# Transposed tiles in four PSUM banks, router sums in two others, and a new order of statistics around a feed-forward stage

### Which function is being tuned?

```python
x = x + _L0_xattn_ref(_layernorm(x), ctx_4096, Wq, Wk, Wv, Wo)      # 32 heads, 4 KV heads, keys = context + x
x = x + _L0_ffn_ref(_layernorm(x), ...)
x = x + _L1_xattn_ref(_layernorm(x), ctx_4096, ...)                 # 32 heads, 8 KV heads, keys = context
x = x + _L1_ffn_ref(_layernorm(x), ...)                             # 1792 wide, gated

# the first feed-forward
logits = xf @ W_router.T                                            # 8 experts
probs = softmax(logits);  topk_p, topk_i = top_k(probs, 2);  topk_p = topk_p / sum(topk_p)
w = sum(one_hot(topk_i, 8) * topk_p[..., None], axis=1)
h = einsum('td,erd->ter', xf, lora_A)                               # rank 16
out = x @ W_base.T + b_base + einsum('ter,eor,te->to', h, lora_B, w) * 2.0
```

### Which lines change?

The stage-1 tiles go in turn to banks 2, 3, 0 and 1, and the router sums to banks 6 and 7. For that TensorE waits for the last addition of the first attention (a0.wo_added) before the first router sum instead of before the base product, and for the last copy of the router sums (f0_rl_out) before the base product. VectorE does the low part of the router weights ahead of the statistics of sequence 2, and the low part of sequence 1 and the normalisation of sequence 2 ahead of the statistics of sequence 3. ScalarE copies the router weights and the tiles of sequence 1 earlier. In the second attention the last two tiles are transposed, copied and subtracted behind key step 2 instead of key step 1, on all three engines.

```diff
--- before.py
+++ after.py
@@ -174,7 +174,7 @@
         psKV = [psQ[0], psQ[1], psO, psW]
 
         psLN = [[bank[n] for n in tiles] for tiles in
-                ((2, 3, 2, 3, 2, 3, 2, 3), (2, 3, 2, 3, 2, 3, 2, 3), (2, 3, 0, 1, 2, 3, 2, 3), (5, 6, 1, 3, 5, 6, 5, 6))]
+                ((2, 3, 2, 3, 2, 3, 2, 3), (2, 3, 0, 1, 2, 3, 0, 1), (2, 3, 0, 1, 2, 3, 2, 3), (5, 6, 1, 3, 5, 6, 5, 6))]
 
         def ln_before(q, tt):
 
@@ -914,18 +914,18 @@
 
             act.wait_ge(a0.pv, STEPS)
             ln_std(1, 0)
+            act.activation(rlw[:, 0, :], rl_raw[:], ACT.Copy).then_inc(f0_hi, 1)
             ln_std(1, 1)
             ln_hi(1, 0)
-            act.activation(rlw[:, 0, :], rl_raw[:], ACT.Copy).then_inc(f0_hi, 1)
+            ln_hi(1, 1)
             ln_std(1, 2)
-            ln_hi(1, 1)
             ln_std(1, 3)
             for tt in range(NT):
                 if tt == 2:
                     ln_hi(1, 2)
                     ln_hi(1, 3)
                 act.wait_ge(f0_rl, tt + 1)
-                act.activation(rl_out[:, tt, :], psS[tt % 2][:, 0:E_ + P], ACT.Copy).then_inc(f0_rl_out, 1)
+                act.activation(rl_out[:, tt, :], bank[6 + tt % 2][:, 0:E_ + P], ACT.Copy).then_inc(f0_rl_out, 1)
                 if tt == 2:
                     act.wait_ge(f0_in, 32)
                     act.activation(wb[:, 0, :], wb_raw, ACT.Copy).then_inc(f0_hi, 1)
@@ -988,7 +988,7 @@
 
                 for t in range(UNROLL):
                     step(0, t)
-                    if t == 1:
+                    if t == 2:
                         ln_hi(2, 3)
                 with act.Fori(1, STEPS1 // UNROLL) as i:
                     for k in range(UNROLL):
@@ -1220,10 +1220,12 @@
                         ln_apply(1, b - 1)
                     if b == 2:
                         ln_lo(1, 0)
+                        f0_weights(0)
+                    if b == 3:
+                        ln_lo(1, 1)
+                        ln_apply(1, 2)
                     if b >= 0:
                         ln_stats(1, b)
-                    if b == 2:
-                        f0_weights(0)
 
             def f0_weights(n):
 
@@ -1232,8 +1234,6 @@
                 dve.tensor_tensor(dst[:, 1, :], src, dst[:, 0, :], ALU.subtract).then_inc(f0_split, 1)
 
             attention()
-            ln_apply(1, 2)
-            ln_lo(1, 1)
             ln_apply(1, 3)
             ln_lo(1, 2)
             ln_lo(1, 3)
@@ -1616,7 +1616,7 @@
                 if tt >= 2:
                     pe.wait_ge(f0_rl_out, tt - 1)
                 for d in range(DT):
-                    last = product(psS[tt % 2][:, 0:CW], pair(xnT_hi, xnT_lo, d, slice(tt * P, (tt + 1) * P)),
+                    last = product(bank[6 + tt % 2][:, 0:CW], pair(xnT_hi, xnT_lo, d, slice(tt * P, (tt + 1) * P)),
                                    hl(rlw_wide, slice(d * w, d * w + CW)), d == 0, d == DT - 1)
                 last.then_inc(f0_rl, 1)
 
@@ -1624,6 +1624,7 @@
 
 
             pe.wait_ge(f0_split, 1)
+            pe.wait_ge(a0.wo_added, 2 * STEPS)
             router_lora(0)
             router_lora(1)
             ln_T(1, 2)
@@ -1646,7 +1647,7 @@
             pe.wait_ge(f0_split, 3)
             pe.wait_ge(bias_rows, 64)
             pe.wait_ge(ones_done, 3)
-            pe.wait_ge(a0.wo_added, 2 * STEPS)
+            pe.wait_ge(f0_rl_out, NT)
             for tt in range(4):
                 base(tt)
             for tt in range(NT):
@@ -1757,8 +1758,8 @@
 
                 for t in range(UNROLL):
                     step(0, t)
-                    if t < 2:
-                        ln_T(2, t + 2)
+                    if t in (0, 2):
+                        ln_T(2, 2 + t // 2)
                 with pe.Fori(1, STEPS1 // UNROLL) as i:
                     for k in range(UNROLL):
                         step(i, k)
```

### Where does the old version spend its time?

The page is one execution under the profiler, slowest core; times in us unless marked ns, Lnnn a source line. Parts: engine busy times, 40 slices in busy tenths (PEclk is TensorE's granted clock), DMA queues, the critical chain, the costliest instruction groups (busy, mean ns, idle before and its releaser), DMA issues.

```text
span 1397.5 us, 25140 instructions
## 1 busy us (share of the span) xinstructions
PE 1348.6 (97%) x7480; PEld 1176.1 (84%) x7480; DVE 863.3 (62%) x1826; ACT 708.7 (51%) x1929; POOL 506.2 (36%) x797
## 2 busy tenths in 40 slices
PE   6989999999999999999999798999999989999998
PEld 6888888888888888888888687999999967888886
DVE  6445666666666666666666767777777785345333
ACT  5556544545545444544545316676676654333332
POOL 2104545445554444554453105555555310001001
PEclk9999999999999999999999999999999999999999
DMA  6684001210112100211000204222222012332331
GB/s 221 239 243 138 31 23 36 73 35 30 30 32 86 32 15 30 68 52 38 23 0 1 76 1 133 79 70 68 79 79 83 15 61 70 107 94 91 101 102 68
DMA packets 79910, 99.68 MB, mean 71 GB/s; under 512 B 15410, under 2 KB 46194, under 8 KB 79732
## 3 DMA queue, kind: packets, MB, share of 16 engines
q1 hardware_dynamic: 79860, 99.05, 22.7%
HBM read 82.18 MB, written 16.84 MB: 71 GB/s over the span
## 4 chain that ended last, share of the span: by engine, by line
PE 90%; DVE 4%; DMA 2%; ACT 2%; SPq 1%; issue 1%; POOL 0%; POOLq 0%; ACTq 0%; DVEq 0%
PE bank L1437 26%; PE bank L1439 26%; PE bank L1438 26%; PE bank L1549 6%; PE bank L1583 1%; PE bank L1584 1%; PE bank L1702 1%; DMA vscr<-arena 1%; PE bank L1476 1%; DVE xn L1107 1%; DVE xnT_lo L1114 1%; DVE arena L1076 1%; PE bank L1695 1%; DMA kscr<-arena 0%; DMA prob<-wk 0%
## 5 line engine op out<-in xcount | busy, mean ns | idle before, releaser
L1437 PE MATMUL bank<-arena 128*128 128x320 f32 (+2 forms) x952 | 344.4, 362 | 6.8 <-DVE arena L1389 3.0
L1439 PE MATMUL bank<-arena 128*128 128x320 f32 (+2 forms) x952 | 338.8, 356 | 0.0
L1438 PE MATMUL bank<-arena 128*128 128x320 f32 (+2 forms) x952 | 337.7, 355 | 0.0
L1175 DVE TENSOR_REDUCE negmax<-bank 128x1 f32<-128x320 f32 x256 | 125.6, 491 | 215.7 <-PE bank L1439 215.7
L888 ACT ACTIVATE arena<-bank 128x384 fp32r<-128x384 f32 x256 | 125.7, 491 | 239.6 <-PE bank L1549 239.2
L1437 PEld LDWEIGHTS bank<-arena 128*128 128x128 f32 x952 | 180.2, 189 | 41.0 <-issue 7.8
L1437 PE MATMUL bank<-xnT_hi,arena 128*128 128x512 f32 x512 | 211.2, 413 | 2.9 <-DVE xnT_lo L1114 2.9
L1438 PEld LDWEIGHTS bank<-arena 128*128 128x128 f32 x952 | 180.4, 190 | 32.2
L1439 PE MATMUL bank<-xnT_lo,arena 128*128 128x512 f32 x512 | 201.3, 393 | 0.0
L1438 PE MATMUL bank<-xnT_hi,arena 128*128 128x512 f32 x512 | 201.0, 393 | 0.0
L1439 PEld LDWEIGHTS bank<-arena 128*128 128x128 f32 x952 | 180.0, 189 | 23.6
(11 more groups left out here) (150 smaller groups left out, 2437.1 us busy)
## 6 DMA issues: line engine op xcount, KB each, us to landing
wo_raw<-wo SPq DMA_DIRECT2D x24, 512.0 KB, 3.6
wq_raw<-wq SPq DMA_DIRECT2D x32, 256.0 KB, 2.6
wq_raw<-wq1T SPq DMA_DIRECT2D x32, 256.0 KB, 2.6
prob<-gateT SPq DMA_DIRECT2D x28, 256.0 KB, 2.9
prob<-upT SPq DMA_DIRECT2D x28, 256.0 KB, 3.4
wo_raw<-downT SPq DMA_DIRECT2D x28, 256.0 KB, 2.6
vscr<-arena SPq DMA_DIRECT2D x24, 256.0 KB, 3.2
arena<-kscr SPq DMA_DIRECT2D x24, 256.0 KB, 3.2
```

Source lines behind the costliest of these rows:

```text
L1175: dve.tensor_reduce(negmax[:, r, 0:1], psS[u % 2][:, 0:keys], AX, ALU.max, negate=True).then_inc(a.negmax, 1)
L1437: pe.matmul(dst, wT[0], mv_[0], start=first, stop=False)
L1438: pe.matmul(dst, wT[1], mv_[0], start=False, stop=False)
L1439: return pe.matmul(dst, wT[0], mv_[1], start=False, stop=last)
```

### How long did it take before?

| what | value |
|---|---|
| median of 3 runs | 1397.7 us |
| lowest | 1396.41 us |
| the profiled execution's own time | 1399.58 us |
| its span in the trace | 1397.5 us |
| TensorE matmul (PE) busy | 1348.6 us, 97% of the span |
| VectorE (DVE) busy | 863.3 us, 62% |
| ScalarE (ACT) busy | 708.7 us, 51% |
| GpSimd (POOL) busy | 506.2 us, 36% |
| chain that ended last, share of PE | 90% |
| mean granted TensorE clock | 0.991 |

### What was predicted before the run?

TensorE, 97% busy, was taken as the bound, so only its gaps around the first feed-forward could move the end. Minus 0.5 (router), plus 0.6 (key step), clock zero: no visible change, 1397.8 us, range 1394.8 to 1400.8.

### Faster or slower?

New time over old: 1.0018, so close to no change.

| | before | after |
|---|---|---|
| median, 20 runs each | 1397.73 us | 1399.97 us |
| lowest | 1393.95 us | 1397.2 us |
| highest | 2484.58 us | 1402.07 us |
| profiled execution, its own time | 1399.58 us | 1400.98 us |
| its span | 1397.5 us | 1398.9 us |

The ratio is 1.0018 with a 95% interval of 1.0011 to 1.0026: the kernel became slower by 0.18%, about 2.5 us (1.5 to 3.6). That is far within 2%, but not nothing. One early run of the kernel before, of 2484.58 us, is a disturbed one and is left out of the ratio.

A forecast was written before the change was run, and what follows sets the result against it.

The forecast's parts named there:

- The first router sum would start 0.6 to 0.7 us later: Ahead of the router sums: waiting for the addition at 787.37 moves the start from 787.51 to about 788.1.
- The later transposes would wait for the normalised tiles only: Around the router: sequence 3's normalised tiles come 1 to 1.5 us earlier, so router sum 2 starts 0.7 to 1.2 earlier.
- the first part: New banks and order around the router, up to the base product: together minus 0.2 to minus 0.7 us.
- The base product would pay about 0.5 us for the last router copy: Ahead of the base product: a router copy of 0.28 us and its hand-over, hidden before, become a wait.
- The transposes filled TensorE's gap of 3.35 us: Second attention: transposes move behind key step 2, which cannot start before about 847.4, when VectorE frees its bank.
- That costs 0.9 us with a reduced clock, and gives 0.5 us without: Scores of the second attention: transposes of about 1 us behind key step 2 give plus 0.9 or minus 0.5 us.
- the +0.6 us in the sum: The second part, the moved key step, as entered in the forecast sum: plus 0.6 us.
- Clock zero on balance: TensorE's gaps become fewer but longer; one 1.7 us loss to reduced clock may vanish or another appear: zero.
- The strongest way to the other side: Longer TensorE gaps bring two more stretches of reduced clock at 1.7 us each: 1402 us, still inside 2%.

### Why the prediction held, and where its sum was off

The prediction was no change that can be seen, 1397.8 us in a range of 1394.8 to 1400.8. Measured were 1399.97 us against 1397.73: inside the range, but slower by 0.18% (0.11 to 0.26%), which 20 runs can tell from nothing. The forecast was no change, and it was inside because the range of 3 us to either side is wider than the miss of 2.2.

The main cause of the measured outcome is the moved key step. With it alone on the kernel before the time was 1400.50 us, ratio 1.0018 (1.0008 to 1.0028), the same ratio as the whole change; with everything else and the key step put back it was 1398.14 us, ratio 1.0001 (0.9989 to 1.0012).

- *The first router sum would start 0.6 to 0.7 us later, because it must wait for the last addition of the first attention.* Right. Counted from the first transposes it started at 7.61 us before and 8.27 after: 0.66 us later, behind an idle time of 3.22 us that names that addition.
- *The later transposes would wait for the normalised tiles only, which the new order brings 1 to 1.5 us earlier; the sum of the first part is -0.2 to -0.7 us.* The tiles are not earlier: VectorE had normalised the last two 14.0 us behind the first transposes before and after. What the new banks took away is the wait for the low parts. The sum came out: with the low clock at about the same early place the base product started 23.78 us behind the first transposes with the new order (everything changed but the key step) and 24.29 and 24.34 with the old one, 0.5 us earlier. The 1.1 us of the one pair of traces (25.86 and 24.74) holds a shift of the low clock too, and the timed runs of this part alone show no gain: -1.5 to +1.7 us. That VectorE's chain of statistics stands close behind showed when the first router sum waited for one addition less: TensorE's idle time of 3.22 us fell to 1.17 and came back as 0.74 and 2.21 us ahead of the next transposes, and the kernel took 1398.85 us, ratio 1.0004 (0.9995 to 1.0013).
- *The base product would pay about 0.5 us for the last router copy.* Right: 0.47 us idle.
- *The transposes filled TensorE's gap of 3.35 us; without them key step 2 cannot start before about 847.4, near its old start, since VectorE frees its bank.* The start was right within a tenth: 7.01 us behind the transposes of tiles 4 and 5 before, 7.00 after. The gap was read wrong: the 3.35 us were idle already, and the transposes took the 1.2 us behind them. So an idle time of 4.55 us came about, and the transposes went behind a step that the scores wait for.
- *That costs 0.9 us with a reduced clock, and gives 0.5 us without.* Both sizes were right: with the move alone and one stretch of low clock the scores started 0.89 us later than before; with the gap filled by matmuls whose result is not read, and the clock full, 0.46 us earlier. But the clock was low there in each of the six traces without a filler, so the +0.6 us in the sum, which counts on a full clock now and then, is too small. The trace of the whole change was 2.0 us later there, with two losses of 1.7 us in a row, and the timed cost of the move alone was 2.5 us (1.1 to 3.9). Nor are the transposes the only way to this cost: with TensorE's old order kept and only ScalarE's and VectorE's work moved the scores still started 0.7 us later than before, since VectorE then subtracts the two tiles right ahead of the last key step's low part, and TensorE waits 2.09 us for it instead of 1.41.
- *Clock zero on balance.* This is the step that failed. The traces lost 8.6 us to low clock between 770 and 1180 us before and 12.0 us after, seven lots of 1.7 us instead of five. Nor is it one draw: by the mean granted clock of every execution the kernel after lost 16.1 us (20 executions), and the kernel before 12.3 (35 executions) and 12.9 (22), with standard errors of 0.4.
- *The strongest way to the other side: two more stretches at 1.7 us each, giving 1402 us.* The two more stretches are what the trace shows. The sum for them was off: 1397.8 + 3.4 is 1401.2, and 1399.97 us were measured. The 3.2 to 3.8 us of additional low clock are more than the 2.5 us of additional time, and part of a loss can be hidden, as the old router order shows: with the low clock under the first two router sums the base product started after 24.3 us, and with it under the later ones after 25.9 to 26.0, since TensorE waits for VectorE between them.

How far the clock is the cause is shown in part. For it speaks that filling the gap of 4.55 us took the moved key step from 1400.50 back to 1397.42 us, ratio 1.0002 (0.9993 to 1.0010), although it adds 3.5 us of work to TensorE, and that the loss to low clock fell from 13.7 (standard error 0.7) to 11.6 us (0.5) over all executions of the two. With the same low clock in the key steps the move costs 0.9 us (one stretch) and 1.1 us (two), and 0.2 us where both orders are filled and the clock is full, each from one pair of traces; so the order costs something by itself, and more where the clock is low. Against a simple account speaks that filling the gap of 3.35 us in the kernel before gained nothing (1399.01 us, ratio 1.0009, 0.9995 to 1.0024): the clock stayed full behind that gap, the scores started 0.65 us earlier, and the rest of the execution had 3.4 us more of low clock than before. Whether the filler brought that about is not shown. It stays open how the 2.5 us divide between the order of work and the low clock, how much of them is paid at the key steps (0.9 to 2.0 us in the traces) and how much behind, and whether the 0.5 us of the part around the router reaches the end. Keeping only TensorE's old order, with ScalarE's and VectorE's moved, gave 1399.65 us, ratio 1.0012 (0.9998 to 1.0025), which can be told neither from the time of the kernel before nor from that of the whole move.

The Trainium skill's page "TensorE: Matmul & The Clock Gate", in the section "What's actually happening", says that the default state of the array's clock is throttled and that activity releases it. The traces agree in that the low clock stands around TensorE's idle times and that dense filler kept it away where the gap was (0.57 before, 1.00 filled, in the window from 847 to 851 us). The Trainium skill gives on the same page, under "Wait — 56ns, not 53.3ns?", start-to-start times of N / 1.2 GHz at the low level, with N the number of columns; for 256 columns that is an estimate of 213 ns, and the traces show 0.21 us.

### What carries over to other kernels?

Before moving work out of the time ahead of a step, ask whether that step can then start any earlier. Here it could not (7.01 us behind the same landmark before, 7.00 after), and the move only lengthened the path to the scores. Ask it for each engine that moves: here VectorE's subtractions, put right ahead of a result that TensorE waits for, were by themselves enough for 0.7 of the 0.9 us that the move cost with the clock low once. A wait taken off an engine that is fed by another engine's chain can come back at the next hand-over, as 3.22 us did as 1.17, 0.74 and 2.21, so find that chain first. And when gaps of a few microseconds are rearranged, compare traces only where the low clock stands at the same place, and count the low clock over all executions; a gain of one stretch in one trace is not yet a gain in time.

### What did the hardware show that was not expected?

The loss to the low clock came in lumps of 1.7 us, singly or two in a row, in all eight traces between 770 and 1180 us, and at places that differ between kernels with the same order of work there. What a lump costs depends on its place. From the first transposes to those of tiles 4 and 5 of the next LayerNorm, with the old router order, it began at 795 to 796 us in three traces, and the stretch took 60.57 to 60.72 us; it began at 786 and 789 us in two, and the stretch took 59.01 and 58.95 us. In the second case TensorE came to the transposes of the last two tiles no later than otherwise (14.71 and 14.75 us behind the first transposes), waiting 1.61 us ahead of them instead of 2.12: the lump was hidden.

Further back the lumps are paid nearly in full, and explain most of the differences between single traces. From the first scores to the end, where no instruction differs, the kernels took 544.0 to 544.2 us with 5.1 us of low clock (up to 1180 us), 545.3 with 6.8, and 546.9 to 547.0 with 8.5.
